# Drawing the first group of a second attention into the end of the layer before it

**Trace summary.** How to read it: one execution, slowest core, us unless ns; L and a number is a source line. 1 busy time by engine, 2 the same in 40 slices (tenths; PEclk the granted TensorE clock), 3 DMA queues, 4 the chain that set the end, 5 groups by cost and what they waited for, 6 DMA issues and landing times.

```text
span 350.4 us, 6874 instructions
## 1 busy us (share of the span) xinstructions
PE 300.3 (86%) x2484; PEld 213.8 (61%) x2484; DVE 206.3 (59%) x589; ACT 134.8 (38%) x309; POOL 56.0 (16%) x73
## 2 busy tenths in 40 slices
PE   1996979388899999999975999989899999964958
PEld 1774548277899999998963766665454555421322
DVE  0454684433465665665266699948739867645653
ACT  1021242243242242242233466529147545615650
POOL 0111000100110110110000001111711210442350
PEclk9999899879999999999997799999999999996996
DMA  7999991003364264053597200000389996899231
GB/s 291 397 435 426 410 316 48 2 0 111 131 241 151 91 239 147 34 181 129 233 353 285 85 2 2 6 4 0 86 299 395 394 354 251 336 358 397 49 46 17
DMA packets 13115, 67.73 MB, mean 193 GB/s; under 512 B 1738, under 2 KB 7322, under 8 KB 8986
## 3 DMA queue, kind: packets, MB, share of 16 engines
q1 hardware_dynamic: 11050, 64.28, 47.9%
q0 software_dynamic: 2032, 3.02, 4.1%
HBM read 61.38 MB, written 5.91 MB: 192 GB/s over the span
## 4 chain that ended last, share of the span: by engine, by line
PE 64%; issue 11%; DMA 10%; DVE 8%; ACT 3%; SPq 1%; DVEq 1%; POOL 1%; ACTq 0%
PE P L340 17%; PE P L460 8%; PE P L448 8%; PE P L628 7%; DMA arena<-experts_dram 7%; PE P L374 4%; PE P L484 4%; PE P L510 3%; PE P L436 2%; PE P L641 2%; DMA vrow<-sorted_x 2%; DMA arena<-patches_dram 2%; PE P L525 1%; DVE arena L996 1%; PE P L535 1%
## 5 line engine op out<-in xcount | busy, mean ns | idle before, releaser
L340 PE MATMUL P<-arena 128*104 128x256 f32 x288 | 73.5, 395 | 9.4 <-DMA arena<-patches_dram 7.1
L340 PEld LDWEIGHTS P<-arena 128*104 128x104 f32 x288 | 47.4, 176 | 22.4 <-issue 8.3
L1290 POOL TENSOR_TENSOR rstd<-var,mhalf 104x1 f32<-104x1 f32 x40 | 21.9, 548 | 210.5 <-DVE var L919 210.5
L628 PE MATMUL P<-arena,cols 128*32 128x512 f32 x288 | 37.3, 664 | 11.1 <-ACT cols L849 9.1
L824 ACT ACTIVATE arena<-arena 128x1024 f32 x31 | 31.5, 1051 | 21.2 <-SPq L325 9.1
L460 PE MATMUL P<-arena 128*128 128x104 f32 x256 | 29.9, 275 | 2.4 <-ACT arena L764 2.4
L460 PEld LDWEIGHTS P<-arena 128*128 128x128 f32 x256 | 29.7, 192 | 3.1 <-issue 1.4
L448 PEld LDWEIGHTS P<-arena 128*128 128x128 f32 x256 | 29.8, 192 | 1.2 <-issue 0.7
L448 PE MATMUL P<-arena 128*128 128x104 f32 x256 | 29.8, 275 | 0.5 <-issue 0.5
L628 PEld LDWEIGHTS P<-arena,cols 128*32 128x32 f32 x288 | 9.1, 120 | 32.6 <-issue 19.1
L764 ACT ACTIVATE arena<-P,arena 128x104 f32<-128x104 f32 x64 | 17.0, 348 | 27.7 <-PE P L448 27.7
(11 more groups left out here) (200 smaller groups left out, 480.3 us busy)
## 6 DMA issues: line engine op xcount, KB each, us to landing
arena<-experts_dram SPq DMA_DIRECT2D x22, 1536.0 KB, 8.4
arena<-experts_dram SPq DMA_DIRECT2D x8, 2048.0 KB, 12.7
arena<-patches_dram SPq DMA_DIRECT2D x4, 624.0 KB, 6.3
sorted_x<-arena SPq DMA_DIRECT2D x1, 2056.0 KB, 35.2
arena<-shared_dram SPq DMA_DIRECT2D x1, 1536.0 KB, 32.4
arena<-w_dram SPq DMA_DIRECT2D x1, 1024.0 KB, 9.8
out_dram<-arena SPq DMA_DIRECT2D x1, 1024.0 KB, 33.7
out_dram<-h POOLq DMA_DIRECT2D x8, 104.0 KB, 4.9
```

Source lines behind the costliest of these rows:

```text
L340: last = mm(P[b][0:a.shape[1], col:col + D], a, rhs(c), start=(c == 0), stop=(c == chunks - 1))
L628: last = mm(P[b][part, :], xT[:, c, part], weights(u)[:, c * INNER:(c + 1) * INNER], start=(c == 0), stop=(c == DC - 1), tile_position=(0, ...
L1290: nc.gpsimd.tensor_tensor(rstd[:, :], var[:, :], mhalf[:, :], ALU.pow).then_inc(s["rstd_ready"], 1)
```

**Old kernel.**

- median of three runs: 354.88 us (352.35 to 355.70)
- the profiled execution: 352.22 us
- its span, first to last instruction: 350.4 us
- mean granted clock of TensorE: 0.951 of full speed

**Reference program.**

```
h = patches @ W, with a class token in front of each image
h = h + attention0(layernorm(h))          # elu+1 linear attention, over the images
h = h + moe0(layernorm(h))                # 8 experts by position in the batch, exact gelu
h = h + attention1(layernorm(h))          # 16 heads of 16, causal, linear
h = h + moe1(layernorm(h))                # 32 experts routed by argmax, and a shared one
```

```
xa = norm(n) @ attn_w.T + attn_b + n;  eo = gelu(xa @ w1 + b1) @ w2 + b2
h  = h + gelu(eo @ next_w.T + next_b);  x2 = layernorm(h)
q, k = elu(x2 @ Wq + bq) + 1, elu(x2 @ Wk + bk) + 1;  v = x2 @ Wv + bv
values = (sum over j <= i of (q_i . k_j) v_j) / (q_i . cumsum(k)_i + 1e-6), per head and image
```

**Modification.** The second attention's `exp1(0)`, `elu1(0)`, `k_evac(0)`, `exp1(1)`, `scores(0)` and `den(0)` move into, or directly behind, the last steps of the first layer's loops, and group 7's `qk1`, `v1`, `z_evac` and `v_evac` move behind them. ScalarE does `exp1(0)` behind `gelu_up(7)`, and `k_evac(0)` and `exp1(1)` behind `gelu_nx(7)`. VectorE does `elu1(0)` behind `eo_evac(7)`, and `z_evac(7)`, `v_evac(7)` at the end of its first attention step. TensorE does `scores(0)`, `den(0)`, `qk1(7)`, `v1(7)`, in this order, ahead of the attention loop. Two waits change: `scores(0)` waits until the copies out of bank 0 are done for all groups, and `av(g)` waits for the values of its own group instead of all.

```diff
 (TensorE)
-            lagged(GROUPS + 3, [(tr1, 1), (tr2, 3), (nx, 2), (xa, 1), (wo, 0), (up, 1), (qk1, 3), (v1, 3), (down, 1)])
+            def but_last(stage):
+                return lambda g: g < GROUPS - 1 and stage(g)
+
+            lagged(GROUPS + 3, [(tr1, 1), (tr2, 3), (nx, 2), (xa, 1), (wo, 0), (up, 1), (but_last(qk1), 3), (but_last(v1), 3), (down, 1)])
...
             def scores(g):
...
+                if g == 0:
+                    pe.wait_ge(s["x2T_ready"], GROUPS)
                 pe.wait_ge(s["q1_ready"], g + 1)
                 pe.wait_ge(s["k1_ready"], 2 * (g + 1))
...
             def av(g):
...
-                if g == 0:
-                    pe.wait_ge(s["v1_ready"], GROUPS)
-                else:
+                pe.wait_ge(s["v1_ready"], g + 1)
+                if g >= 1:
                     pe.wait_ge(s["val_ready"], g)
...
-            lagged(GROUPS + 4, [(av, 1), (logits, 4), (tr3, 3), (den, 0), (scores, 0), (wo1, 1), (spread, 0), (shared_first, 2)])
+            scores(0)
+            den(0)
+            qk1(GROUPS - 1)
+            v1(GROUPS - 1)
+
+            def but_first(stage):
+                return lambda g: g > 0 and stage(g)
+
+            lagged(GROUPS + 4, [(av, 1), (logits, 4), (tr3, 3), (but_first(den), 0), (but_first(scores), 0), (wo1, 1), (spread, 0), (shared_first, 2)])
 (ScalarE)
-            lagged(GROUPS + 3, [(nT_evac, 1), (x2_evac, 3), (gelu_nx, 2), (gelu_up, 1)])
...
+            def attention_front(g):
+                if g == GROUPS - 1:
+                    exp1(0)
+
+            def attention_keys(g):
+                if g == GROUPS - 1:
+                    k_evac(0)
+                    exp1(1)
+
+            lagged(GROUPS + 3, [(nT_evac, 1), (x2_evac, 3), (gelu_nx, 2), (attention_keys, 2), (gelu_up, 1), (attention_front, 1)])
...
-            exp1(0)
-            lagged(GROUPS + 3, [(spread_evac, 1), (k_evac, 0), (x3_evac, 3), (lambda g: g + 1 < GROUPS and exp1(g + 1), 0), (relu_scores, 0), (expand, 0)])
+            lagged(GROUPS + 3, [(spread_evac, 1), (lambda g: g > 0 and k_evac(g), 0), (x3_evac, 3),
+                                (lambda g: 0 < g < GROUPS - 1 and exp1(g + 1), 0), (relu_scores, 0), (expand, 0)])
 (VectorE)
-            lagged(GROUPS + 3, [(nx_evac, 2), (xa_evac, 1), (h2_norm, 2), (h1_norms, 0), (z_evac, 3), (v_evac, 3), (eo_evac, 1), (h2_bias, 2)])
...
+            def attention_front(g):
+                if g == GROUPS - 1:
+                    elu1(0)
...
+            lagged(GROUPS + 2, [(nx_evac, 2), (xa_evac, 1), (h2_norm, 2), (h1_norms, 0), (but_last(z_evac), 3), (but_last(v_evac), 3), (eo_evac, 1),
+                                (attention_front, 1), (h2_bias, 2)])
...
-            lagged(GROUPS + 2, [(elu1, 0), (val_norm, 1), (h3_moments, 2), (inverse, 0), (mask_scores, 0), (x3_scale, 2)])
+            def last_group(g):
+                if g == 0:
+                    z_evac(GROUPS - 1)
+                    v_evac(GROUPS - 1)
+
+            lagged(GROUPS + 2, [(lambda g: g > 0 and elu1(g), 0), (val_norm, 1), (h3_moments, 2), (inverse, 0), (mask_scores, 0), (x3_scale, 2), (last_group, 0)])
```

**Outcome.** Run time went down by 1.1%.

The changed kernel's four runs have a median of 351.16 us (349.69 to 352.02) beside 355.29 us (352.35 to 355.92) for the kernel before; the ratio is 0.9893, 95% interval 0.9861 to 0.9925. It was measured twice more, on other occasions: 347.71 us (ratio 0.9809, 0.9767 to 0.9850) and 351.14 us (0.983, 0.9773 to 0.9887).

The account below looks back on a forecast made before the run. TensorE, busy 86%, was taken to lose time at the seam before the second attention, by a hole and the half clock behind it. 3.79 + 2.00 = 5.79 us off the median 354.88 gave 349.1 us; range 346.0 to 352.5.

Parts of the forecast that it names:

- `elu1(0)` behind `eo_evac(7)`, +0.75: First layer's drain on VectorE: elu1(0) makes nx_evac(7) later by 0.75 us, bounds 0.7 to 0.87.
- Table loads, 0: ScalarE in the drain: three table loads instead of one, taken as hidden, price 0; 1.3 us if the Gelu load were held.
- Rival B: ScalarE: the table switch lies on the path, by a held Gelu load or slower switch, 1.3 us; 350.4 us, chance 0.10.
- `qk1(7)` 2.02 later: TensorE: with scores(0) and den(0) ahead of it, qk1(7) starts at 183.39, 2.02 us later than before.
- first gain: Start of the second attention: elu1(1) on VectorE starts at 187.19 instead of 190.98, 3.79 us earlier.
- Second gain: Attention step elu1(1) to elu1(2): 4.72 in place of 6.72 us if the clock stays at 1.00; 2.00 us, bounds 0 to 2.0.
- rival A: Half clock returns ahead of den(1), leaving 3.79 us of gain; 351.1 us, chance 0.19.
- the likeliest case: Whole kernel: clock kept and table switches hidden, 349.1 us, by itself 346.5 to 350; chance 0.60.
- thin place: TensorE ahead of den(1), with only spread(0) and av(0) to do while VectorE does elu1(1); clock expected to stay.
- the hole of before: Seam before the second attention: 3.2 us with TensorE busy for 0.39 us, then granted clock 0.50 for 10.1 us.
- Rival C: Thin spot ahead of scores(0) drops the clock from the drain on, doubling scores(0) and qk1(7); 354.1 us, chance 0.08.
- The prefetches and the tail: SyncE's last two prefetches wait 2.02 us longer, covered by some 40 us; what follows the attention moves with its end.

Follow-up runs that it names:

- elu_ahead: Changed kernel with elu1(0) ahead of eo_evac(7) in VectorE's queue instead of behind it: 350.03 us, ratio 0.9843.
- before_fill: Kernel before plus seven float32 matmuls nobody reads, five ahead of den(0), two between scores(0) and spread(0): 352.56 us, ratio 0.9916.
- before_clock: Kernel before plus float32 matmuls nobody reads, ten ahead of den(0), five between av(0) and den(1): 355.79 us, ratio 1.0025.
- project_first: Changed kernel with group 7's projections and evacuations back in their old places, elementwise work still drawn into the drain: 351.89 us against 354.64.
- keep_clock: Changed kernel plus six float32 matmuls nobody reads on TensorE between av(0) and den(1): 350.82 us, ratio 0.9895.
- wide: Changed kernel plus four VectorE additions nobody reads ahead of elu1(1), widening TensorE's idle place ahead of den(1): 350.93 us, ratio 0.9909.

**Why the prediction was right, point by point.**

- *`elu1(0)` behind `eo_evac(7)`, +0.75*: 0.70 measured, and `elu_ahead` takes just that away.
- *Table loads, 0*: right. No pause follows a load: the Exp at 184.84 starts 0.01 us after its load ends, against the drain of 1.38 us that the Trainium skill, "ScalarE: Activation LUTs", "What ACT_TABLE_LOAD costs", counts. Rival B falls.
- *`qk1(7)` 2.02 later, first gain 3.79*: `qk1(7)` started 187.42 - 179.48 = 7.94 us after `eo_evac(7)`, 1.82 later than the 6.12 of before; the first gain was 15.73 - 11.73 = 4.00 us. Of the 0.20 us that the sum had too much, 0.05 is the drain; 0.07 is `scores(0)` and `den(0)`, 1.31 in place of 1.38; and 0.08 is the wait ahead of `scores(0)`, which starts 0.06 us behind the x2 copy. The 0.14 us taken for it was a misreading: in the kernel before `qk1(7)` started 0.14 us behind `z_evac(6)` (181.23), which released it, and 0.25 us behind the copy.
- *Second gain 2.00 if the clock stays*: 6.72 - 4.71 = 2.01 us where it stays (second and third profile). Their total, 27.48 - 21.47 = 6.01, stands beside 5.79 forecast. Where it falls (first profile) 3.68 us are left beside the 3.79 of rival A.
- *What failed is the footing of the likeliest case*: I read "the clock is kept" as one outcome and put its thin place near to the row that kept its clock. Both outcomes come true, from one execution to the next, so the measured time is a mixture. The first four runs, at 351.16, are rival A's 351.1, and their profile has half clock from 193 to 200, which the prediction listed among the signs of being wrong (0.50 between 182 and 198); that the number lies in its range is owed to the range reaching past A. The six of the second occasion, at 347.71, are below the forecast of 349.1, but four of them have a clock of 0.960 or 0.961, and what these gain isn't of this stage. The median of all sixteen, 349.7, is close to the forecast, but as the middle of a mixture, which the forecast wasn't meant to be: that is luck.
- *What was wrong in the split*: the hole of before cost more clock than the 2.00 us that I booked. 1.10 us of the first gain is clock, too (`elu1(0)` to `elu1(1)` 5.81 against 4.71 in `before_fill`): `den(0)` and `scores(0)` already ran at half. Of 6.01 us, order has 2.90 and clock 3.11.
- *Whole times*: from the kernel before at 0.942 (354.65) it is 4.99 us to the changed one at 0.956 and 2.63 us to it at 0.946, about 1 us less than the 6.01 and 3.68 of the stage. In the two profiles that kept the clock the rest lies outside of the stage: ahead of `eo_evac(7)` they are 0.4 and 0.5 us longer than `before_clock`, the old order with as much half clock before 85 us, and behind the attention 0.2 and 0.6 us longer than the kernel before.
- *Rival C's place is real*: `project_first` fell there. In the three profiles of the changed kernel it did not. C's price left out `den(0)` and `v1(7)`, which lie on the same path; at half clock they took 0.20 and 0.84 us more in `project_first`.
- *The prefetches and the tail*: from the route's issue to the end the profiles of the changed kernel take 122.9 to 124.5 us beside 123.8 before; no delay by the moved `v1_ready` shows.

Not settled: why the same program drops its clock in one execution and not in another. From `eo_evac(7)` to `den(1)` TensorE's work starts at the same times, to 0.02 us, in the three profiles of the changed kernel, and only in the first does the clock fall. Nor is it settled whether the stretch up to the drain is longer in the changed kernel: `eo_evac(7)` comes at 177.9 to 179.8 in all eleven profiles that have the drawn-in work, at 175.2 to 177.7 in the three with the old order. The 175.2 goes with 10.2 us of half clock before 85 us, in `before` and `before_fill`; `before_clock` (177.7) and all eleven have 17.1. Beyond that the eleven are up to 2.1 us later than `before_clock`, 0.1 to 1.2 us of it by the first norm, ahead of all that was changed; three profiles of the old order are too few to say why.

**What to carry to other kernels.**

Where a stage ends on a serial chain, look in each in-order queue for work of the next stage that has its data already: here it saved 2.9 us without taking a single instruction away. Read the granted clock beside such a hole, since half of the cost in these profiles was the clock behind it; and where a short idle place remains, a little matmul work that nobody reads can hold the clock, if it is first measured and fits the place (in `keep_clock` it was too much). A saving that hangs on the clock is a mixture over executions: give a number for each clock, not one.

**What the runs showed of the hardware that was not expected.**

- An idle place of 1.69 us on TensorE was followed by half clock in one profile of a kernel and not in two others; one of 3.03 us (`wide`) was followed by 1.9 us of work at full clock before the fall.
- The granted clock stayed at half through stretches of nearly unbroken work: 7.00 us with TensorE busy for 6.99 (first profile of the changed kernel), 10.10 with 8.75 before the change, and 6.70 with 6.35 in `project_first`, there mostly the full-size matmuls of `qk1(7)` and `v1(7)`, so small matmuls alone aren't the reason.
- A float32 matmul of 128x256 with 128 columns of weights is recorded as two and takes 0.23 to 0.28 us for each (1.13 us for four, 1.56 us for six, 2.32 us for ten, 2.86 us for twelve).
